# A head of 13 tiles instead of 14, and the order of small steps beside the attention, in a two-layer decoder on one core

## The edit

The head has 13 tiles; tiles 13, 14 and 15 are late, over two units each, with their six projection matmuls at new steps. The table of the exponential is loaded by a first small Exp behind tile 9 of the head, not right before the attention. GpSimd starts on tile 8 when the first unit's values are staged. The four bias additions are separate steps: two between late tiles 10 and 12, two in units 8 and 10. VectorE normalises tiles 13 and 14 in unit 5 and tile 15 in unit 6.

```diff
@@ -50,8 +50,8 @@
 LN_CN = tuple(range(LN_C, LN_C + E - 2)) + (LN_C + E, LN_C + E + 3)
 LN_DN = (LN_CN[6] - 2, LN_CN[6] - 1, LN_CN[7] - 2, LN_CN[7] - 1) + tuple(range(LN_CN[7] + 1, LN_E))
 
-HT = 14
-SPREAD = {3: (0, 0), 6: (1, 0), 9: (0, 1), 12: (1, 1), 16: (0, 2), 19: (1, 2)}
+HT = 13
+SPREAD = {2: (0, 0), 4: (1, 0), 6: (0, 1), 8: (1, 1), 11: (0, 2), 13: (1, 2)}
 
 UX = T * KD
 AHEAD = 3
@@ -429,17 +429,23 @@
                     ins = pool.tensor_tensor(lo, src[:, m], hi, ALU.subtract)
                 ins.then_inc(sem("qk_lo"), 1)
 
+            def x_plus_bias(g):
+                pool.wait_ge(sem("x_tr"), 4 * g + 4)
+                pool.tensor_tensor(X[:, 4 * g:4 * g + 4, :], X[:, 4 * g:4 * g + 4, :],
+                                   bq4[:, 3:4, :].to_broadcast([P, 4, D]), ALU.add).then_inc(sem("x_plus_bo"), 1)
+
+            pool.wait_ge(sem("vs"), 1)
             late_norm(TB)
             for t in range(TB, T):
                 if t + 1 < T:
                     late_norm(t + 1)
                 late_low(t)
-            pool.wait_ge(sem("x_tr"), T)
-            for g in range(G4):
-                ins = pool.tensor_tensor(X[:, 4 * g:4 * g + 4, :], X[:, 4 * g:4 * g + 4, :],
-                                         bq4[:, 3:4, :].to_broadcast([P, 4, D]), ALU.add)
-                ins.then_inc(sem("x_plus_bo"), 1)
+                if t in (TB + 2, TB + 4):
+                    x_plus_bias((t - TB) // 2 - 1)
             for q in range(8):
+                if q < 2:
+                    pool.wait_ge(sem("att"), 2 * q + 2)
+                    x_plus_bias(2 + q)
                 ln_power(LN_A + q, 2, 2 * (q % 2))
             for hop in range(2):
                 for g in range(G4):
@@ -589,6 +595,9 @@
                     norm(t - 1)
                 if t in (TB - 1, TB):
                     high(t - 2)
+                if t == TB + 1:
+                    act.wait_ge(sem("j_exp"), 1)
+                    act.activation(jred, jred, ACT.Exp)
 
             def exps(u, kt):
                 for half in range(2):
@@ -599,8 +608,6 @@
                     act.activation(PT[kt % 2][:, half], PS[:, 2 * (n % 3):2 * (n % 3) + 2, :], ACT.Exp,
                                    scale=DH ** -0.5 / QK_UP ** 2).then_inc(sem("exp_done"), 1)
 
-
-            act.activation(jred, jred, ACT.Exp)
             for u in range(UN):
                 for kt in range(TB):
                     exps(u, kt)
@@ -996,7 +1003,7 @@
 
                 t = TB * (r // 4) + r % 4
                 dve.wait_ge(sem("wo_mm"), r + 1)
-                dve.wait_ge(sem("x_plus_bo"), G4)
+                dve.wait_ge(sem("x_plus_bo"), G4 if r >= 4 else 2)
                 xv = X[:, t:t + 5:4, :]
                 link(dve.tensor_tensor(xv, bank(b).rearrange("p (h d) -> p h d", h=2), xv, ALU.add))
                 stats((pair(r), 2), 2 * (r % 2)).then_inc(sem("ln_stat"), 1)
@@ -1012,17 +1019,17 @@
                     stage_values(u + 1)
                 if 1 <= u <= 9:
                     quantised((u - 1) // 3, (u - 1) % 3)
-                late = HT + u // 3
-                if late < T and u % 3 == 0:
+                late = HT + u // 2
+                if late < T and u % 2 == 0:
                     late_x(late)
+                if late < T and u % 2 == 1:
+                    late_biased(late)
                 if u < HT - TB:
                     late_qn(TB + u)
-                if u == HT - TB:
-                    for t in range(HT, T):
+                if u in (HT - TB, HT - TB + 1):
+                    for t in range(HT, T - 1) if u == HT - TB else (T - 1,):
                         late_qn(t)
-                if late < T and u % 3 == 1:
-                    late_biased(late)
-                if late < T and u % 3 == 2:
+                if late < T and u % 2 == 1:
                     late_v(late)
                 if u >= NP:
                     q = (u - NP) // 2
@@ -1569,7 +1576,7 @@
                     for n in range(2 * (TB * u + kt) + 3, 2 * (TB * u + kt) + 5):
                         if n < 2 * TB * UN:
                             scores(n)
-                    late, step = HT + u // 3, TB * (u % 3) + kt
+                    late, step = HT + u // 2, TB * (u % 2) + kt
                     if late < T and step == 0:
                         late_turn(late)
                     values(u, kt)
```

## The computation

```python
q = quat_norm(quat_linear(x, qW, qb)); k = quat_norm(quat_linear(x, kW, kb))
v = quat_linear(x, vW, vb)
scores = jnp.einsum('bthd,bshd->bhts', q_, k_) * Dh ** -0.5
scores = scores + jnp.mean(jnp.sin(J[:T])) * 0.1
attn = jax.nn.softmax(scores, axis=-1)
out = jnp.einsum('bhts,bshd->bthd', attn, v_).reshape(B, T, D)
x = _layernorm(x + quat_linear(out, oW, ob))
# then memory attention, eight experts, a long convolution, cross-attention, a quantised FFN
```

## Where the time went without the edit

| | us |
|---|---|
| three timed runs | 841.64, 839.37, 842.55 |
| the profiled execution's own time | 846.17 |
| its span in the trace | 844.2 |
| busy in the span: TensorE, VectorE, ScalarE, GpSimd | 733.6, 544.0, 542.9, 199.0 |
| first exponential of the attention, from the span's start | 64.42 |
| TensorE and ScalarE busy in the 20 us from 80 to 100 | 19.07, 19.76 |
| mean granted TensorE clock of the span | 0.949 of full |

### One profiled run, no edit

How to read it: one execution, slowest core, us unless ns; L and a number is a source line. 1 busy time by engine, 2 the same in 40 slices (tenths; PEclk the granted TensorE clock), 3 DMA queues, 4 the chain that set the end, 5 groups by cost and what they waited for, 6 DMA issues and landing times.

```text
span 844.2 us, 10886 instructions
## 1 busy us (share of the span) xinstructions
PE 733.6 (87%) x3860; PEld 405.0 (48%) x3860; DVE 544.0 (64%) x1203; ACT 542.9 (64%) x912; POOL 199.0 (24%) x237
## 2 busy tenths in 40 slices
PE   3998999989999989999799998678798999993497
PEld 2652222212222228887688886344444754441386
DVE  4683747674232227879414739859977487888886
ACT  3639999989999973414132152565787453698991
POOL 1661131250000003025004013375554200000012
PEclk9899999999999999999899999589999899997598
DMA  7311214123272422020145000002100000000002
GB/s 203 104 25 31 46 26 89 26 63 51 63 224 51 96 74 70 32 91 10 32 168 200 0 1 1 0 0 76 35 5 0 2 1 0 1 0 0 1 25 75
DMA packets 57373, 42.13 MB, mean 50 GB/s; under 512 B 36866, under 2 KB 54120, under 8 KB 57192
## 3 DMA queue, kind: packets, MB, share of 16 engines
q1 hardware_dynamic: 57176, 41.31, 17.5%
q10 hardware_dynamic: 144, 0.13, 0.1%
HBM read 28.59 MB, written 4.46 MB: 39 GB/s over the span
## 4 chain that ended last, share of the span: by engine, by line
PE 53%; ACT 21%; DVE 18%; issue 4%; POOL 2%; DMA 1%; SPq 1%; POOLq 0%; DVEq 0%; ACTq 0%
ACT arena L599 14%; PE banks L2017 7%; PE banks L1512 6%; PE banks L2025 5%; PE banks L1802 5%; PE banks L1790 5%; PE banks L1498 3%; PE banks L1482 3%; DVE arena L961 2%; DVE arena L969 2%; DVE arena L1342 2%; PE banks L1699 2%; PE banks L1917 2%; PE banks L1860 1%; ACT arena L777 1%
## 5 line engine op out<-in xcount | busy, mean ns | idle before, releaser
L599 ACT ACTIVATE arena<-banks 128x1024 f32<-128x1024 f32 x256 | 239.3, 1049 | 7.6 <-PE banks L1512 6.4
L1512 PE MATMUL banks<-arena 128*32 128x512 f32 x1024 | 136.4, 604 | 2.3 <-DVE arena L1038 2.1
L1498 PE MATMUL banks<-arena 64*128 64x512 f16 x512 | 87.8, 384 | 15.1 <-ACT arena L599 7.9
L377 POOL TENSOR_SCALAR arena<-arena 128x2 f32<-128x2 f32 (+1 forms) x38 | 11.9, 314 | 347.7 <-DVE arena L964 347.7
L2017 PE MATMUL banks<-arena 128*128 128x512 f32 x192 | 83.1, 594 | 1.1 <-DVE arena L1358 0.9
L1498 PEld LDWEIGHTS banks<-arena 64*128 64x128 f16 x512 | 21.3, 93 | 118.9 <-ACT arena L599 105.5
L690 ACT ACTIVATE arena<-banks,arena 128x77 f32<-128x77 f32 x256 | 59.1, 365 | 23.2 <-DVE arena L1266 23.2
L2025 PE MATMUL banks<-arena 128*128 128x256 f32 x192 | 44.4, 396 | 26.8 <-ACT arena L798 26.8
L1802 PE MATMUL banks<-arena 128*128 128x256 f32 x256 | 57.8, 387 | 5.8 <-DVEq L1188 5.8
L2017 PEld LDWEIGHTS banks<-arena 128*128 128x128 f32 x192 | 36.2, 190 | 47.4 <-issue 43.4
L499 POOL TENSOR_TENSOR arena<-arena 128x616 f32<-128x616 f32 x32 | 42.2, 1320 | 60.0 <-DVE arena L1274 59.9
(11 more groups left out here) (252 smaller groups left out, 1313.6 us busy)
## 6 DMA issues: line engine op xcount, KB each, us to landing
arena<-in_L_ffn_w SPq DMA_DIRECT2D x16, 1024.0 KB, 7.5
w_kept<-arena SPq DMA_DIRECT2D x3, 768.0 KB, 3.6
arena<-w_kept SPq DMA_DIRECT2D x3, 768.0 KB, 5.0
arena<-in_x SPq DMA_DIRECT2D x4, 512.0 KB, 8.6
out_x<-arena SPq DMA_DIRECT2D x3, 512.0 KB, 2.9
arena<-in_L_ffn_b SPq DMA_DIRECT2D x1, 1024.0 KB, 9.0
arena<-in_L_ffn_w_gate SPq DMA_DIRECT2D x1, 768.0 KB, 8.3
arena<-in_L_ffn_w_up SPq DMA_DIRECT2D x1, 768.0 KB, 10.0
```

The source lines that it names most:

```text
L599: act.activation(PT[kt % 2][:, half], PS[:, 2 * (n % 3):2 * (n % 3) + 2, :], ACT.Exp, scale=DH ** -0.5 / QK_UP ** 2).then_inc(sem("exp_don ...
L1498: mm = pe.matmul(bank(2 * (n % 3) + h), KT[u % 2][64 * h:64 * h + 64, P * kt:P * kt + P], QT[u % 2][64 * h:64 * h + 64, 512 * half:512 * h ...
L1512: mm = pe.matmul(PS[32 * j:32 * j + 32, 6, :], VS[w][:, kt, h, :], PT[kt % 2][:, half, h, :], start=(kt == 0), stop=(kt == TB - 1))
```

## Timing with the edit

The edit hardly moved the run time (-0.48%).

The kernel after took 838.70 us, the median of 12 runs (834.45 to 841.42), against 841.88 us before (12 runs, 839.37 to 847.26). The two medians lie 3.2 us apart. The ratio, taken over all the runs, is 0.9952 with an interval of 0.9929 to 0.9975, which is 4.0 us less, 2.1 to 6.0 by the interval; the two means (842.6 and 838.6 us) lie 4.0 us apart too.

What follows compares the result with a forecast made beforehand. ScalarE's exponentials were taken to set the pace in the attention units, TensorE close behind. 4.0 + 2.8 - 2.2 - 0.5 = 4.1 us less gave 837.5 us, with 8 chances in 10 for 833.5 to 841.0.

Steps and rivals of the forecast that it cites:

- the two costs of the third late tile: Attention units: 2.2 us charged for added TensorE projections, and 0.5 us for a late evacuation of unit 5.
- The head: Up to the first exponential: one tile less, faster staging copies and an earlier table load, taken as 4.0 us gained.
- the tile: Head: one tile less ends TensorE's work there some 2.6 us sooner.
- the later start of GpSimd: Head: with GpSimd held back, VectorE's first staging copies take 0.62 instead of 2.16 us, worth about 1.2 us.
- the earlier table load: Head: the 1.28 us load before the first exponential overlaps the first scores; moving it gives perhaps 0.5 us.
- the keys' transposes: Head: issued late, they may then bind; 4.0 us was taken for the head.
- The stall ahead of unit 8: Staging for unit 8: bias additions in quarter pieces should delay nothing, removing the exponentials' 2.83 us idle; 2.8 us gained.
- What the third late tile costs TensorE: Attention units: six more projections of 0.70 us, 4.2 us in all, into small slack; 2.2 us charged.
- Unit 5: Two tiles normalised besides late bias and values; VectorE's evacuation may come late by 0.5 us.

## Review

### Why the time came out as predicted, and where the sum was off

The forecast was 837.5 us, a gain of 4.1 us, with a range of 833.5 to 841.0; the kernel took 838.7, a gain of 3.2 us between the medians and 4.0 us by the ratio (2.1 to 6.0). Direction and size held, in part by luck: the two costs of the third late tile were each wrong by 1.0 to 1.2 us and cancel, and the sum of 4.1 us lies 1.2 us below the 5.26 us that the traces show, almost all of it a head that was put too low.

A unit is one pair of heads of the attention, some 15 us; it ends with its evacuation, VectorE's copy of its output out of PSUM. Unit 8 is the first of the second batch, and unit 7 stretches when the staging for unit 8 is late. A late tile is one that is projected inside the units and not in the head.

**Main cause.** The gain comes from waits that three small steps remove (GpSimd starts later beside the head, the table of the exponential is loaded earlier, the bias additions are split), not from the shorter head. With those steps alone and the head left at 14 tiles, the kernel took 838.4 us (ratio 0.9943), the same as the whole change (838.7, ratio 0.9952). Between the projection of tile 11 and the first copy of the memory attention, at full clock, it takes 275.00 us before, 270.08 with the small steps alone and 269.74 with all of the change. The 4.92 us of the small steps are 1.25 us in the head beside VectorE's shorter copies, 0.89 us where the table load stood, and 2.79 us ahead of unit 8. The tile moved on top is worth 0.34 us: it spares the head 2.8 us and costs units 0 to 6 2.5 us, and the stall it could also have removed ahead of unit 8 is gone already.

**The head (predicted 4.0 us, measured 4.94).** From the projection of tile 11 to the first exponential it takes 6.28 us instead of 11.22. The prediction had 2.6 us for the tile, 1.2 us for the later start of GpSimd, 0.5 us for the earlier table load, together 4.3, and took 4.0 in case the keys' transposes came to bind. The traces show 2.66, 1.39 and 0.89 us. One projection less is 2.66 us. Tile 12's projection starts 1.39 us sooner, since the staging copies beside it take 0.63 instead of 2.16 us. From the first scores to the first exponential it takes 0.43 instead of 1.33 us, as the table load no longer stands there, and from the last projection to the first scores it takes 3.27 us, before 3.26: the keys do not bind. The most mis-sized of the terms is the table load.

The terms are not independent. With GpSimd's wait alone taken out of the kernel after, the first exponential came 2.12 us later: 1.40 us for tile 12's projection and 0.72 us because the keys' transpose, issued behind the slow copies, comes later and the first scores wait for it. In that state the early table is worth little: with the tile alone moved and the table loaded last it takes 8.63 us from the projection of tile 11 to the first exponential, with GpSimd's wait taken out and the table early 8.40. So the same load was worth 0.23 us while the keys bound, and 0.89 us with the keys out of the way.

**The stall ahead of unit 8 (predicted 2.8 us, measured 2.80).** Unit 7 lasts 14.73 us instead of 17.53. The reason given, that the four bias additions on GpSimd hold up VectorE's copies, holds for the kernel before: with the additions split, beside the other two small steps, and the head left at 14 tiles it lasts 14.74 us, and the copies take 0.63 us. But the prediction credited the split alone and did not see that moving the tile cures the same wait. Moving the tile alone, with the additions still in one piece, gives 14.74 us as well, as does the whole change with the additions put back together: tile 15 is then normalised early in unit 6, the 9.3 us of additions are more than half over when the staging begins, the copies take 3.4 to 4.7 us, and unit 7 hides that. The stall was counted once, and rightly, yet two parts of the change each remove it.

The Trainium skill, "SBUF — State Buffer", section "SBUF: two separate sides", says that VectorE and GpSimd share one pair of ports as an exclusive lock: of an operation of VectorE that uses it and one of GpSimd, the one that starts first keeps it to its end and the other waits. VectorE's side of this agrees with the traces: four copies beside four additions of 2.37 us took 9.32 us, one addition's time for each copy, where the same four take 0.63 us alone. Where the staging began 5.0 and 6.3 us behind the start of the additions, during the third of them, the copies took 4.68 and 3.37 us and ended about 0.35 us behind the last addition. A wait of GpSimd does not show: its four additions took 9.34 us together, and one with no such copies beside it 2.37 us.

**What the third late tile costs TensorE (predicted 2.2 us, measured 1.0).** With one normalisation taken out of unit 5, units 0 to 6 together are 1.02 us longer than before, although 4.2 us of projections more lie in them. Most of them fit into TensorE's slack; the prediction charged about half of them.

**Unit 5 (predicted 0.5 us, measured 1.5).** VectorE has two normalisations there behind the late bias, and GpSimd's work on tiles 13 and 15 falls just beside the second one: four two-input steps of 128x128, 0.29 us otherwise, take 0.50 to 1.01 us, and the one-input step ahead of them takes 0.66 instead of 0.23. These five steps lose 2.2 us, more than the evacuation is late, so by this estimate it would have been on time without GpSimd beside it; that was not run by itself. The evacuation comes late and unit 5 lasts 16.69 us; with tile 14's normalisation moved to unit 6 it lasts 15.14, and the kernel took 835.8 us (ratio 0.9929). The prediction named the place but allowed nothing for GpSimd in it; this is the term that it put too low. Together the two costs were put at 2.7 us and are 2.51: two errors that cancel.

**From 5.3 us in the traces to 4.0 us in the runs.** The interval (2.1 to 6.0 us) holds both, and the 3.2 us between the medians. The single runs scatter with the clock: the kernel before took a mean of 845.8 us in five runs with a mean granted clock of 0.949 and 840.2 us in four with 0.960. Straight lines of one slope through the 77 runs of all kernels whose clock is known (5.5 us for each 0.01 of clock) put the kernel after 5.3 us below the one before (give or take 0.8), the small steps alone 5.0 (0.8), the tile alone 3.1 (0.8), the change with the bias in one piece 5.8 (0.9), and the change with one normalisation in unit 5 8.2 (1.1). The last is more than its trace shows (6.8 us); that difference stays open.

### What to carry to other kernels

Before work is moved out of a head into a filled loop, price both ends: here 2.8 us left the head and 2.5 us came back, most of that through one overloaded place, which moving one step to the next unit mended. When VectorE's short copies on SBUF take several times their usual duration, look at what GpSimd does in the same microseconds; shifting a start or an addition by a few us cost nothing here, and starting the additions earlier was as good as splitting them, as unit 7 had room for what was left. A shift can also move the slow copies to a place where nobody waits: with GpSimd's later start the first unit's copies fell from 2.16 to 0.63 us, the second unit's rose from 0.62 to 2.24 us, and the scores did not wait for those. Two parts of a change that cure the same wait are worth it once; run each alone before crediting either.

### What the runs showed that was not expected

Beside GpSimd's work, two-input float32 operations of VectorE are slow too, not only copies: in unit 5 a step of 0.29 us took up to 1.01 us beside GpSimd's 1.09 us.

TensorE's clock fell to half for some 3 to 4 us inside the attention in two profiled executions, once in unit 0 (after TensorE had been busy for 1.48 of 4 us) and once at the start of unit 6 (after 1.57 us of idle time behind the late evacuation). Each cost 1.3 us. The kernel after has a wait of 1.58 us at the same place and kept its clock in the profiled execution, so the fall is not tied to the wait alone. In the whole kernel the clock moves single runs by more than this change does: 843.25 us is the median of 23 runs of the kernel before, and they lie between 839.49 and 846.97.
